# Attention block with relative positions and an expert layer on eight cores: every second copy of the transposed weights goes to the scalar engine

## Chip, cores and metric

One Trainium2 chip, eight cores, each of which computes one of the eight batch entries with the same program and no exchange between cores. The metric is the device time in microseconds of the slowest core. The engines are called TensorE (PE in the rows; PEld is its weight load), the vector engine or DVE, the scalar engine or ACT, GpSimd or POOL, and the sync engine SP, whose queue issues most of the DMAs.

## What is computed

The reference, cut to what matters: a causal attention with 16 heads of 64 and a learned relative position for keys and values, then a top-1 expert layer with 8 experts, both with a layernorm before and a residual around.

```python
def attn(x):                                   # per batch entry: T = 2048, C = 1024
    q, k, v = split(x @ w_attn)                # 16 heads, d = 64
    rel = tril(idx[:, None] - idx[None, :])
    att = q @ k.T * scale + einsum('td,tsd->ts', q, embk[rel])
    att = softmax(where(causal, att, -inf))
    y = att @ v + einsum('ts,tsd->td', att, embv[rel])
    return y @ w_proj
def ffn(x):                                    # argmax expert e of 8, hidden 2048
    h = relu(x @ W1[e] + b1[e])
    return (h @ W2[e] + b2[e]) * max_prob
x = x + attn(layernorm(x))
x = x + ffn(layernorm(x))
```

## The kernel before

The program is written out by hand: a helper `emit` (its instructions all carry line 61, its waits line 60) appends each instruction to the list of one engine, together with the semaphore values that it waits for. So the order on each engine is the order in which the Python code calls the helper. Each engine takes its list in order.

Stages: a layernorm with transposes; four groups g of four heads, each group begun by a QKV stage (192 matmuls of 128x512 and 24 copies on ACT); then the output projection; then the expert layers, which take nearly half of the time. The change touches the heads alone.

A head has two phases.

The *previous-write phase* (loop at line 388) goes over 16 blocks i of 128 rows. TensorE multiplies q by the position table (one matmul for i < 4, two from i = 4) into one of four banks `ps_s`. ACT casts the second half into `prev_sb` (DVE the first half, from i = 4), and from i = 8 ACT fills a constant part ("add" from `zero_bf`). SP then issues a DMA of `prev_sb` to the HBM tensor `prevh`. `prev_sb` has two slots, so the cast of block i waits for the DMA of block i-2 (semaphores `s_prv`).

The *strip phase* (loop at line 481) goes over 16 strips i of 128 query rows, each with i // 4 + 1 chunks of 512 keys. Per chunk: a score matmul into a bank `ps_s` (TensorE), the addition of `rel_sb`, read back skewed from `prevh` (DVE), an exponential into `att_sb` (ACT). The strip is written skewed to the HBM tensor `bmath` (SP). After strips 3, 7, 11 and 15 SP issues eight transposing DMAs from `bmath` to `bt_sb`, which wait for those writes; `fin_closure` multiplies them four strips later, followed by a reciprocal on DVE.

What is done with a strip's exponentials is deferred: `trav_closure` (line 553) of strip i is put into `pending_trav` (line 636), and the list is emptied by one when it holds more than three, that is behind the score matmuls, additions and exponentials of strip i+3. The closures of strips 13, 14 and 15 are left over and are called in the next head's previous-write phase ahead of its blocks 4, 8 and 12 (line 391); after the last head they run one after the other.

A closure handles the strip's i+1 tiles of 128x128 in groups q4 of four. For each group `emit_trans` transposes the tiles on TensorE into a PSUM bank, `ps_t` for even groups and `ps_t2` for odd ones; `emit_copy` copies the bank into a half of `attT_sb` on DVE; `emit_avs` multiplies them by v (`vaug_sb`) into `ps_y`. The order for four groups is: transposes 0, transposes 1, copy 0; transposes 2, value matmuls 0, copy 1; transposes 3, value matmuls 1, copy 2; value matmuls 2, copy 3; value matmuls 3. Transposes q4 wait for copy q4-2 (their bank), copy q4 waits for its transposes and for value matmuls q4-2 (its half of `attT_sb`), value matmuls q4 for copy q4. A closure has 1, 2, 3 or 4 groups (strips 0 to 3, 4 to 7, 8 to 11, 12 to 15).

Of the kernel before, what the change touches and what calls it, by code (L numbers as in the profile page):

```python
# [67 lines left out]
def build(debug=False):  # L68
# [33 lines left out]
    EM = P.emit  # L102

    with ExitStack() as gctx:
# [20 lines left out]
        s_pe = SM("s_pe")  # L125
        s_act = SM("s_act")
        s_dve = SM("s_dve")
# [85 lines left out]
        with ExitStack() as actx:  # L213
# [7 lines left out]
            attT_sb = EA(nc.sbuf_tensor("attT_sb", [128, 1024], BF16))  # L221
# [15 lines left out]
               incs=[(s_dve, 1)])  # L237
            MS_D2 = s_dve.n

            for p in range(2):  # L240
                for g16 in range(16):
# [4 lines left out]
                       waits=([(s_dve, MS_D)] if (p == 0 and g16 == 0) else []),  # L246
                       incs=[(s_pg, 16)])
# [20 lines left out]

            ps_t_guard = [0]
            ps_t_guard_d = [0]  # L270
            ps_t2_guard_d = [0]
            ps_s_guard = [(0, 0)] * 4
            ps_y_guard = [0, 0]
            aux_guard = [0]
# [53 lines left out]
            for g in range(4):  # L328
# [41 lines left out]
                for hl in range(4):  # L370
# [110 lines left out]
                    for i in range(NT):  # L481
# [71 lines left out]
                        def trav_closure(i=i, nch=nch, att_base=att_base, ssl=ssl,  # L553
# [3 lines left out]
                            nst = i + 1  # L557
                            ngr = (nst + 3) // 4
                            copy_dve = {}

                            def gspan(q4):
                                return q4 * 4, min(q4 * 4 + 4, nst)

                            def tbank(q4):
                                return ps_t if q4 % 2 == 0 else ps_t2

                            def emit_trans(q4):
                                j0, j1 = gspan(q4)
                                cov = chunk_act[min((j1 - 1) // 4, nch - 1)]
                                gd = copy_dve.get(  # L570
                                    q4 - 2,
                                    ps_t_guard_d[0] if q4 % 2 == 0 else ps_t2_guard_d[0])
                                for st in range(j0, j1):
                                    EM("tensor", "transpose",
                                       tbank(q4)[:, (st % 8) * 128: (st % 8 + 1) * 128],
                                       att_sb[:, att_base + st * 128: att_base + (st + 1) * 128],
                                       eye_sb[:],
                                       waits=([(s_act, max(cov, ps_t_guard[0])),
                                               (s_dve, gd)] if st == j0 else []),
                                       incs=([(s_pe, 1)] if st == j1 - 1 else []))  # L580
                                return s_pe.n

                            def emit_copy(q4, pv):
                                j0, j1 = gspan(q4)
                                EM("vector", "tensor_copy",
                                   attT_sb[:, (j0 % 8) * 128: (j0 % 8) * 128 + (j1 - j0) * 128],
                                   tbank(q4)[:, (j0 % 8) * 128: (j0 % 8) * 128 + (j1 - j0) * 128],
                                   waits=[(s_pe, pv)], incs=[(s_dve, 1)])
                                copy_dve[q4] = s_dve.n
                                if q4 % 2 == 0:  # L590
                                    ps_t_guard_d[0] = s_dve.n
                                else:
                                    ps_t2_guard_d[0] = s_dve.n

                            def emit_avs(q4):
                                j0, j1 = gspan(q4)
                                atv = copy_dve[q4]
                                for st in range(j0, j1):
                                    EM("tensor", "matmul",
                                       ps_y[ypar][0:66, (i % 4) * 128:(i % 4 + 1) * 128],  # L600
# [1 line left out]
                                       attT_sb[:, (st % 8) * 128:(st % 8 + 1) * 128],  # L602
                                       start=(i % 4 == 0 and st == 0), stop=False,
                                       skip_group_check=True,
                                       waits=([(s_dve, atv), (s_act, VAUG_ACT)] +
                                              ([(s_dve, ps_y_guard[ypar])]
                                               if (i % 4 == 0 and st == 0) else [])),
                                       incs=([(s_pe, 1)] if st == j1 - 1 else []))
# [521 lines left out]
```

How the kernel before makes its waits and increments, by code:

```python
        def fn(h, method=method, args=args, kw=kw, wl=wl, il=il):  # L58
            for sh, v in wl:
                h.wait_ge(sh, v)
            ins = getattr(h, method)(*args, **kw)
            for sh, k in il:
                ins.then_inc(sh, k)
# [979 lines left out]
            def _final(h, OUT0=OUT0, OUT1=OUT1, DBG_D=s_dbg.n):  # L1043
                h.wait_ge(s_out[0].h, OUT0)
                h.wait_ge(s_out[1].h, OUT1)
                if DBG_D:
                    h.wait_ge(s_dbg.h, DBG_D)
```

## Time and profile before

| | |
|---|---|
| three runs | 4851.1, 4985.46, 5096.17 us; median 4985.46 us |
| the profiled execution | 4862.87 us |
| its span, slowest core (core 6) | 4861.3 us |
| spans of the eight cores | 4814.0 to 4861.3 us |
| instructions on that core | 48621 |
| TensorE busy | 3445.1 us (71% of the span) |
| DVE and ACT busy | 1307.9 and 1309.9 us (27% each) |
| copies `attT_sb` <- `ps_t` on DVE | 640, 226.9 us busy |

The span is what the profiler recorded on the slowest core between its first and last instruction; the time of the execution lies 1.6 us above it. The profile comes as one page and as a trace that can be asked for windows, groups of instructions, waits and a timeline. In the rows, `out<-in` are the program's tensors, a number behind x is a count, and square brackets hold the idle time of the engine before the instruction and what ended it. Neighbouring instructions of one kind are merged into one row. The time is measured from the start of the span.

### The profile page before, as it was taken

The page shows a single profiled execution, that of the slowest core. Times are in us where ns is not written, and L with a number is a line of the kernel's source. Part 1 is how long each engine was busy: PE and PEld are TensorE (multiplying, and loading weights), DVE is VectorE, ACT ScalarE, POOL GpSimd, SP SyncE. Part 2 cuts the span into 40 slices and gives each one's busy share as a digit, 9 for nine tenths or more (in the row PEclk, how much of TensorE's full clock was granted, in tenths as well). Part 3 has the DMA queues.
Part 4 walks back from the last instruction along what each step waited for, and adds up shares of the span by engine and source line. Part 5 has one row for each costly group of instructions (what it writes and reads, how often), then busy time and mean ns, then how long its engine had stood idle before and what let it go on. Part 6 is the DMA issues. An engine that isn't in the chain of part 4 may idle for free.

```text
span 4861.3 us, 48621 instructions; the slowest of 8 cores (4814.0 to 4861.3 us)
## 1 busy us (share of the span) xinstructions
PE 3445.1 (71%) x16065; PEld 1569.0 (32%) x16065; DVE 1307.9 (27%) x2303; ACT 1309.9 (27%) x2274; POOL 213.7 (4%) x373
## 2 busy tenths in 40 slices
PE   0456657666565666766666118999999999999991
PEld 0222223222232222332222003444444444444440
DVE  0045442444424544244442210100011110001111
ACT  3433333233333333333330331122211112221110
POOL 1100001000010000000000010001010101010003
PEclk9955557555575555755558559999999999999995
DMA  5244543555454444244444223123040404040303
GB/s 131 49 134 131 127 126 92 119 128 126 121 98 125 131 130 132 77 132 126 131 135 129 70 44 52 35 35 57 14 70 1 70 1 70 1 70 11 60 1 134
DMA packets 455410, 415.89 MB, mean 86 GB/s; under 512 B 304464, under 2 KB 353632, under 8 KB 455160
## 3 DMA queue, kind: packets, MB, share of 16 engines
q1 hardware_dynamic: 409856, 336.72, 25.4%
q0 software_dynamic: 45312, 76.06, 9.7%
q8 instruction: 138, 2.26, 0.2%
q14 instruction: 104, 0.85, 0.1%
HBM read 264.16 MB, written 157.29 MB: 87 GB/s over the span
## 4 chain that ended last, share of the span: by engine, by line
PE 58%; DMA 12%; issue 10%; DVE 7%; ACT 6%; SPq 6%; POOL 1%; DVEq 0%; ACTq 0%; POOLq 0%
PE ps_h L61 18%; PE ps_v L61 18%; PE ps_s L61 11%; PE ps_y L61 7%; SPq L61 6%; DMA prevh<-prev_sb 5%; DVE ps_s L61 3%; PE ps_t L61 3%; DVE attT_sb L61 2%; DMA xt_sb<-x 2%; ACT xn_sb L61 1%; DMA bmath<-att_sb 1%; ACT prev_sb L61 1%; DMA bt_sb<-bmath 1%; DMA xt_sb<-x_spill 1%
## 5 line engine op out<-in xcount | busy, mean ns | idle before, releaser
L61 PE MATMUL ps_v<-w_sb,h_sb 128*128 128x512 bf16 x4096 | 889.2, 379 | 34.0 <-ACT h_sb L61 34.0
L61 PE MATMUL ps_h<-xn2T,w_sb 128*128 128x512 bf16 x4096 | 890.8, 379 | 30.6 <-DMA w_sb<-w 30.6
L61 ACT ACTIVATE h_sb<-ps_h,b1c_sb 128x512 bf16<-128x512 f32 x512 | 351.9, 687 | 1459.5 <-PE ps_h L61 1459.5
L61 DVE SCALAR_TENSOR_TENSOR acc_sb<-ps_v,g_sb,acc_sb 128x512 bf16<-128x512 f32 x256 | 192.3, 751 | 1649.1 <-PE ps_v L61 1649.1
L61 PEld LDWEIGHTS ps_v<-w_sb,h_sb 128*128 128x128 bf16 x4096 | 398.5, 98 | 524.6 <-issue 48.8
L61 PEld LDWEIGHTS ps_h<-xn2T,w_sb 128*128 128x128 bf16 x4096 | 400.9, 98 | 515.5 <-issue 33.8
L61 ACT ACTIVATE att_sb<-ps_s,cst_sb 128x512 bf16<-128x512 f32 x640 | 395.7, 686 | 572.0 <-DVE ps_s L61 455.2
L61 PE MATMUL ps_t<-eye_sb,att_sb 128*128 128x128 bf16 x2176 | 291.9, 292 | 312.1 <-DVE attT_sb L61 309.8
L61 PE MATMUL ps_y<-attT_sb,vaug_sb 128*66 128x128 bf16 x2176 | 314.3, 305 | 275.8 <-DVE attT_sb L61 269.2
L61 DVE TENSOR_TENSOR ps_s<-ps_s,rel_sb 128x512 f32<-128x512 f32 (+3 forms) x624 | 386.2, 669 | 141.3 <-PE ps_s L61 125.0
L61 PEld LDWEIGHTS ps_t<-eye_sb,att_sb 128*128 128x128 bf16 x2176 | 191.7, 129 | 521.6 <-issue 521.6
L61 PEld LDWEIGHTS ps_y<-attT_sb,vaug_sb 128*66 128x66 bf16 x2176 | 234.9, 166 | 334.0 <-issue 330.4
L61 DVE COPY attT_sb<-ps_t 128x512 bf16<-128x512 bf16 (+3 forms) x640 | 226.9, 378 | 301.3 <-PE ps_t L61 194.3
L61 PE MATMUL ps_s<-embkRT_sb,qkv_sb 64*128 64x512 bf16 x448 | 196.3, 573 | 148.6 <-ACT prev_sb L61 99.7
L61 DVE RECIPROCAL fin_sb<-fin_sb 1x512 f32<-1x512 f32 x64 | 214.0, 3344 | 287.3 <-ACT fin_sb L61 287.3
L61 PE MATMUL ps_s<-qkv_sb 64*128 64x512 bf16 x640 | 285.3, 573 | 0.0
L61 ACT CAST prev_sb<-ps_s 128x512 bf16<-128x512 f32 x256 | 146.3, 583 | 449.0 <-DMA prevh<-prev_sb 278.3
L61 PE MATMUL ps_y<-bt_sb,e_sb 128*66 128x512 bf16 x512 | 214.5, 572 | 30.9 <-DMA bt_sb<-bmath 30.7
L61 DVE CAST prev_sb<-ps_s 128x512 bf16<-128x512 f32 (+1 forms) x192 | 119.6, 624 | 278.2 <-DMA prevh<-prev_sb 277.4
L61 PE MATMUL ps_s<-xnT,wqkv_sb 128*128 128x512 bf16 x768 | 173.1, 389 | 1.2 <-ACT xnT L61 1.2
L61 POOL DMA_DIRECT2D w_sb<-w x192 | 101.7, 587 | 1521.6 <-PE ps_h L61 1345.1
L61 PEld LDWEIGHTS ps_s<-embkRT_sb,qkv_sb 64*128 64x128 bf16 x448 | 44.0, 109 | 269.6 <-issue 265.8
(83 smaller groups left out, 1404.0 us busy)
## 6 DMA issues: line engine op xcount, KB each, us to landing
w_sb<-w POOLq DMA_DIRECT2D x64, 512.0 KB, 15.7
w_sb<-w POOLq DMA_DIRECT2D x128, 256.0 KB, 13.5
prevh<-prev_sb SPq DMA_DIRECT2D x80, 384.0 KB, 2.3
rel_sb<-prevh SPq DMA_DIRECT2D x80, 384.0 KB, 6.0
bmath<-att_sb SPq DMA_DIRECT2D x80, 384.0 KB, 4.2
xt_sb<-x SPq DMA_DIRECT2D x32, 512.0 KB, 4.1
rel_sb<-prevh SPq DMA_DIRECT2D x64, 256.0 KB, 4.3
xt_sb<-x_spill SPq DMA_DIRECT2D x32, 512.0 KB, 4.0
```

The source lines that it names most:

```text
L61: ins = getattr(h, method)(*args, **kw)
```

## The change

`emit_copy` looks at the group's number. Even groups (bank `ps_t`) are copied by DVE as before. Odd groups (bank `ps_t2`) are copied by ACT, with `scalar.copy` in place of `vector.tensor_copy`, at the same point of the program. The waits follow: transposes of odd groups wait for ACT's copy two groups before (or the last one of the closure before, `ps_t2_guard_a`), and value matmuls of odd groups wait for ACT's semaphore. In a head, 16 of 40 copies move; nothing else is added, removed or moved.

```diff
 def emit_trans(q4):
-    gd = copy_dve.get(
-        q4 - 2,
-        ps_t_guard_d[0] if q4 % 2 == 0 else ps_t2_guard_d[0])
+    if q4 % 2 == 0:
+        gw = [(s_dve, copy_dve.get(q4 - 2, ps_t_guard_d[0]))]
+    else:
+        gw = [(s_act, copy_act.get(q4 - 2, ps_t2_guard_a[0]))]
...
-           waits=([(s_act, max(cov, ps_t_guard[0])),
-                   (s_dve, gd)] if st == j0 else []),
+           waits=([(s_act, max(cov, ps_t_guard[0]))] + gw
+                  if st == j0 else []),
...
 def emit_copy(q4, pv):
     j0, j1 = gspan(q4)
-    EM("vector", "tensor_copy",
-       attT_sb[:, (j0 % 8) * 128: (j0 % 8) * 128 + (j1 - j0) * 128],
-       tbank(q4)[:, (j0 % 8) * 128: (j0 % 8) * 128 + (j1 - j0) * 128],
-       waits=[(s_pe, pv)], incs=[(s_dve, 1)])
-    copy_dve[q4] = s_dve.n
+    dst = attT_sb[:, (j0 % 8) * 128: (j0 % 8) * 128 + (j1 - j0) * 128]
+    srcb = tbank(q4)[:, (j0 % 8) * 128: (j0 % 8) * 128 + (j1 - j0) * 128]
     if q4 % 2 == 0:
+        EM("vector", "tensor_copy", dst, srcb,
+           waits=[(s_pe, pv)], incs=[(s_dve, 1)])
+        copy_dve[q4] = s_dve.n
         ps_t_guard_d[0] = s_dve.n
     else:
-        ps_t2_guard_d[0] = s_dve.n
+        EM("scalar", "copy", dst, srcb,
+           waits=[(s_pe, pv)], incs=[(s_act, 1)])
+        copy_act[q4] = s_act.n
+        ps_t2_guard_a[0] = s_act.n
...
 def emit_avs(q4):
-    atv = copy_dve[q4]
+    aw = ([(s_dve, copy_dve[q4])] if q4 % 2 == 0
+          else [(s_act, copy_act[q4])])
...
-           waits=([(s_dve, atv), (s_act, VAUG_ACT)] +
+           waits=(aw + [(s_act, VAUG_ACT)] +
```

How the instructions stand, at three places. First ACT at the start of the second head, from the casts of blocks 0 and 1 on. Before:

```order
L61 CAST prev_sb<-ps_s 128x512 [waits s_pe] x2
L61 CAST prev_sb<-ps_s 128x512 [waits s_pe,s_prv2]
L61 CAST prev_sb<-ps_s 128x512 [waits s_pe,s_prv3]
L61 CAST prev_sb<-ps_s 128x512 [waits s_pe,s_prv2]
L61 CAST prev_sb<-ps_s 128x512 [waits s_pe,s_prv3]
L61 CAST prev_sb<-ps_s 128x512 [waits s_pe,s_prv2]
```

Now:

```order
L61 CAST prev_sb<-ps_s 128x512 [waits s_pe] x2
L61 CAST prev_sb<-ps_s 128x512 [waits s_pe,s_prv2]
L61 CAST prev_sb<-ps_s 128x512 [waits s_pe,s_prv3]
L61 COPY attT_sb<-ps_t 128x512 [waits s_pe]
L61 COPY attT_sb<-ps_t 128x256 [waits s_pe]
L61 CAST prev_sb<-ps_s 128x512 [waits s_pe,s_prv2]
L61 CAST prev_sb<-ps_s 128x512 [waits s_pe,s_prv3]
L61 CAST prev_sb<-ps_s 128x512 [waits s_pe,s_prv2]
L61 CAST prev_sb<-ps_s 128x512 [waits s_pe,s_prv3]
L61 COPY attT_sb<-ps_t 128x512 [waits s_pe]
L61 COPY attT_sb<-ps_t 128x384 [waits s_pe]
```

The copies of groups 1 and 3 of the last head's strip 13 (the COPY rows, 512 and 256 wide) stand between the casts of blocks 3 and 4, behind two casts that wait for the DMAs of blocks 0 and 1 (`s_prv2`, `s_prv3`); those of strip 14 stand in the same way between the casts of blocks 7 and 8.

Second TensorE in the same closure, from its transposes of group 3 to the matmuls of block 4. Before:

```order
L61 MATMUL ps_t<-eye_sb,att_sb 128x128 [waits s_dve]
L61 MATMUL ps_t<-eye_sb,att_sb 128x128
L61 MATMUL ps_y<-attT_sb,vaug_sb 66x128 x4
L61 MATMUL ps_y<-attT_sb,vaug_sb 66x128 [waits s_dve]
L61 MATMUL ps_y<-attT_sb,vaug_sb 66x128 x3
L61 MATMUL ps_y<-attT_sb,vaug_sb 66x128 [waits s_dve]
L61 MATMUL ps_y<-attT_sb,vaug_sb 66x128
L61 MATMUL ps_s<-embkRT_sb,qkv_sb 128x512 [waits s_act] x4
```

Now:

```order
L61 MATMUL ps_t<-eye_sb,att_sb 128x128 [waits s_act]
L61 MATMUL ps_t<-eye_sb,att_sb 128x128
L61 MATMUL ps_y<-attT_sb,vaug_sb 66x128 x4
L61 MATMUL ps_y<-attT_sb,vaug_sb 66x128 [waits s_dve]
L61 MATMUL ps_y<-attT_sb,vaug_sb 66x128 x3
L61 MATMUL ps_y<-attT_sb,vaug_sb 66x128 [waits s_act]
L61 MATMUL ps_y<-attT_sb,vaug_sb 66x128
L61 MATMUL ps_s<-embkRT_sb,qkv_sb 128x512 x4
```

The transposes of group 3 and the value matmuls behind them, and the last value matmul, now wait for ACT (`s_act`) where they waited for DVE; the matmuls of block 4 stand behind them as before.

Third ACT in strips 8 to 10 of the first head. Before:

```order
L61 ACTIVATE att_sb<-ps_s,cst_sb 128x512 [waits s_dve] x2
L61 ACTIVATE att_sb<-ps_s,cst_sb 128x512 [waits s_dve,s_pe,s_bw1]
L61 ACTIVATE att_sb<-ps_s,cst_sb 128x512 [waits s_dve] x2
L61 ACTIVATE att_sb<-ps_s,cst_sb 128x512 [waits s_dve,s_pe,s_bw2]
L61 ACTIVATE att_sb<-ps_s,cst_sb 128x512 [waits s_dve] x2
L61 COPY fin_sb<-ps_y 2x512 [waits s_pe]
```

Now:

```order
L61 ACTIVATE att_sb<-ps_s,cst_sb 128x512 [waits s_dve] x2
L61 COPY attT_sb<-ps_t 128x256 [waits s_pe]
L61 ACTIVATE att_sb<-ps_s,cst_sb 128x512 [waits s_dve,s_pe,s_bw1]
L61 ACTIVATE att_sb<-ps_s,cst_sb 128x512 [waits s_dve] x2
L61 COPY attT_sb<-ps_t 128x384 [waits s_pe]
L61 ACTIVATE att_sb<-ps_s,cst_sb 128x512 [waits s_dve,s_pe,s_bw2]
L61 ACTIVATE att_sb<-ps_s,cst_sb 128x512 [waits s_dve] x2
L61 COPY attT_sb<-ps_t 128x512 [waits s_pe]
L61 COPY fin_sb<-ps_y 2x512 [waits s_pe]
```

Behind the three exponentials of each strip there is now one copy (256, 384, 512 wide), of the closure of the strip three before.

## Rows read from the trace of the kernel before

**Rows 1.** The page: engines' busy time, and granted clock in 40 slices.
```profile
PE 3445.1 (71%) x16065; PEld 1569.0 (32%) x16065; DVE 1307.9 (27%) x2303; ACT 1309.9 (27%) x2274; POOL 213.7 (4%) x373
...
PEclk9955557555575555755558559999999999999995
```

**Rows 2.** Windows of one head: engines' busy us, clock, DMA share, GB/s.
```profile
359.20:393.90 34.70, 21.24 (x104) 9.97 (x104) 11.49 (x31) 13.65 (x26) 0.00 (x0) 0.50 0.36 130
393.90:485.20 91.30, 58.24 (x254) 25.82 (x254) 49.88 (x77) 31.35 (x52) 0.00 (x0) 0.57 0.48 128
```

**Rows 3.** Waits, 250 to 2600 us: total us, times, longest.
```profile
PE ps_t L61 <- DVE attT_sb L61: 309.8, 128, 9.0
...
PE ps_y L61 <- DVE attT_sb L61: 269.2, 183, 5.6
ACT prev_sb L61 <- DMA prevh<-prev_sb: 261.6, 88, 13.2
```

**Rows 4.** Groups by form, 250 to 2600 us: busy us, mean ns, idle before.
```profile
L61 ACT ACTIVATE att_sb<-ps_s,cst_sb 128x512 bf16<-128x512 f32 x640 | 395.7, 686 | 572.0 <-DVE ps_s L61 455.2 <-PE ps_s L61 67.2 <-PE ps_t L61 49.4
...
L61 DVE COPY attT_sb<-ps_t 128x512 bf16<-128x512 bf16 x448 | 176.3, 417 | 256.8 <-PE ps_t L61 194.3 <-PE ps_y L61 60.4
L61 ACT CAST prev_sb<-ps_s 128x512 bf16<-128x512 f32 x243 | 138.8, 583 | 431.5 <-DMA prevh<-prev_sb 261.6 <-PE ps_s L61 163.5 <-PE ps_t L61 5.5
...
L61 ACT COPY vaug_sb<-ps_t 128x256 bf16<-128x256 bf16 x64 | 23.6, 368 | 29.0 <-PE ps_t L61 29.0
...
L61 DVE COPY attT_sb<-ps_t 128x256 bf16<-128x256 bf16 x64 | 18.2, 285 | 14.3 <-PE ps_y L61 14.1
```

**Rows 5.** Timeline at a head's start: start us, us, what, idle before it.
```profile
347.94 11.09 SPq L61 DMA_TRANSPOSE bt_sb<-bmath  x8
...
351.67 1.57 PE L61 MATMUL ps_y<-attT_sb,vaug_sb 128*66 128x128 bf16 x10
...
352.41 0.29 DVE L61 COPY attT_sb<-ps_t 128x256 bf16<-128x256 bf16 x1 [0.21 <-PE ps_y L61]
...
353.17 1.03 PE L61 MATMUL ps_s<-embkRT_sb,qkv_sb 64*128 64x512 bf16 x2
...
360.87 1.15 ACT L61 CAST prev_sb<-ps_s 128x512 bf16<-128x512 f32 x2 [11.55 <-DMA prevh<-prev_sb]
...
363.29 1.25 ACT L61 CAST prev_sb<-ps_s 128x512 bf16<-128x512 f32 x2 [1.27 <-DMA prevh<-prev_sb]
...
366.94 1.07 ACT L61 CAST prev_sb<-ps_s 128x512 bf16<-128x512 f32 x2 [2.39 <-DMA prevh<-prev_sb]
...
368.65 0.59 PE L61 MATMUL ps_t<-eye_sb,att_sb 128*128 128x128 bf16 x4 [2.07 <-DVE attT_sb L61]
...
371.45 3.62 PE L61 MATMUL ps_s<-embkRT_sb,qkv_sb 64*128 64x512 bf16 x8
...
372.62 0.59 ACT L61 CAST prev_sb<-ps_s 128x512 bf16<-128x512 f32 x1 [4.62 <-PE ps_s L61]
...
378.20 0.72 ACT L61 ACTIVATE prev_sb<-zero_bf,plast_sb 128x512 bf16<-128x512 bf16 x1
...
379.17 0.63 PE L61 MATMUL ps_t<-eye_sb,att_sb 128*128 128x128 bf16 x4
```

**Rows 6.** Timeline of strips 10 and 12 of the same head.
```profile
439.63 1.84 ACT L61 ACTIVATE att_sb<-ps_s,cst_sb 128x512 bf16<-128x512 f32 x3 [2.09 <-PE ps_s L61]
...
441.09 1.03 PE L61 MATMUL ps_y<-attT_sb,vaug_sb 128*66 128x128 bf16 x8 [0.65 <-DVE attT_sb L61]
...
458.24 2.43 ACT L61 ACTIVATE att_sb<-ps_s,cst_sb 128x512 bf16<-128x512 f32 x4 [1.67 <-DVE ps_s L61]
...
460.49 0.37 PE L61 MATMUL ps_t<-eye_sb,att_sb 128*128 128x128 bf16 x2 [1.80 <-DVE attT_sb L61]
...
461.80 0.19 PEld L61 LDWEIGHTS ps_y<-attT_sb,vaug_sb 128*66 128x66 bf16 x2 [0.32 <-issue]
```

**Rows 7.** Timeline of ACT in a head behind a QKV stage.
```profile
815.91 0.59 ACT L61 CAST prev_sb<-ps_s 128x512 bf16<-128x512 f32 x1 [2.05 <-DMA prevh<-prev_sb]
```

More of the change, by code:

```diff
@@ L270, in build @@
             ps_t_guard_d = [0]
-            ps_t2_guard_d = [0]
+            ps_t2_guard_a = [0]
             ps_s_guard = [(0, 0)] * 4
@@ L559, in trav_closure @@
                             copy_dve = {}
+                            copy_act = {}
                             def gspan(q4):
```

## The prediction

> **What bounds the kernel now.** First the page's busy shares and granted clock [rows 1]. The vector engine (DVE) and the scalar engine (ACT) are each busy 27% of the span, so neither is short of capacity. In the attention stage the clock row stands at 5 tenths, TensorE's 1.2 GHz level, beside 9 tenths in the expert layers: it waits often. Then the windows of one head, 347.5 to 485.2 us [rows 2]: a previous-write phase of 34.7 us and a strip phase of 91.3 us, in neither of which is any engine full. The waits [rows 3] say that work is handed over in series: TensorE waits 309.8 us (128 times) and 269.2 us (183 times) for the vector engine's copies into attT_sb, and ACT 261.6 us (88 times) for the prevh writes. So a copy is worth not its length but how much later it ends than what TensorE does in the meantime.
>
> Names: strips i = 0 to 15; S, A, E are a strip's score matmuls, additions (DVE) and exponentials (ACT); T0 to T3, C0 to C3, V0 to V3 are the transposes, copies and value matmuls of the four groups of a deferred closure. The closure of strip i-3 runs inside strip i; those of strips 13, 14, 15 run in the next head before its previous-matmuls 4, 8, 12.
>
> **What moves.** C1 and C3 go from DVE to ACT. C1 exists in closures 4 to 15 (widths 128, 256, 384, then nine of 512), C3 in closures 12 to 15 (128 to 512): 16 of 40 copies a head, 256 of 640. DVE copies take 417 ns at 512 columns and 285 at 256. ACT shows 368 ns for 256 bf16 columns out of ps_t, and 583 for 512 f32 columns out of ps_s [all rows 4]. The slope, 215 ns over 256 columns, gives the estimates 0.26, 0.37, 0.48, 0.58 us for 128 to 512. Bounds for the 512 copy, which the trace lacks on ACT: 0.37 (the 256 row) and 0.72 (the longest ACT row at 512, the fill of prev_sb [rows 5]); I take 0.58, same engine, same width, same source memory. Two ACT instructions back to back start about 0.1 us before the first one's recorded end (two 0.59 casts take 1.07 in [rows 5]), and TensorE starts some 0.1 us after a copy's end (between C3's end at 352.70 and matmul 4 at 353.17 lie two tiles, 0.21, and both ends of the hand-over; I take 0.11). A tile of 128 columns takes TensorE 0.107 us at 1.2 GHz.
>
> **Term A, closure 13 in a head that follows one of its group (12 heads).** The order shows C1 and C3 on ACT behind the casts of blocks 2 and 3, which wait for the prevh writes of blocks 0 and 1. These sit on the sync queue behind eight transposes, 347.94 to 359.03 [rows 5]. DVE has nothing ahead, so before, the closure was over at 353.17, when matmul 4 started, 8 us before its casts could run. Now: casts 2 and 3 start at 360.87 and 361.43; C1 361.92 to 362.50; T3 (2 tiles) 362.61; V1 362.82; C3 starts 0.74 after V1's start (351.67 to 352.41 before), 363.56 to 363.93; matmul 4 follows 0.47 after C3's end (352.70 to 353.17 before), at 364.40. ACT's cast follows a block's first matmul by 1.17 (371.45 to 372.62), so cast 4 comes at 365.57 instead of 363.29: +2.3; cast 5 by the same spacing of matmuls +2.5. The prevh writes are a chain (cast, write, cast two blocks on), so this passes through. I take 2.4: 12 x 2.4 = 28.8 us. Bounds: 0 if the writes catch up, 2.4 + 3.65 if the shift costs another round (363.29 to 366.94, cast 4 to cast 6).
>
> **Term B, the three heads behind a QKV stage.** No transposes delay the writes there; cast 3 ends at 813.86 (815.91 less 2.05 idle [rows 7]). The same steps put matmul 4 at 816.24, cast 4 at 817.4 against 815.91 (+1.5), cast 5 about +0.4. I take 1.0: 3.0 us.
>
> **Term C, closures 14 and 15 (15 heads).** There both engines stand behind the same kind of cast, so C0 and C1 start together. C3 of closure 14 (384 wide) costs 0.48 for 0.35: +0.12. In closure 15 ACT has the fill of block 11 (378.20 + 0.72 = 378.92) ahead: C1 ends at 379.4, T3 starts at 379.53 instead of 379.17 [rows 5], and C3 is 0.16 longer: +0.53. Together 0.65 x 15 = 9.8 us.
>
> **Term D, the strips (16 heads).** C1 now stands behind the strip's last E instead of behind C0. In strip 10 three E start at 439.63 and are over at 441.47; the third, 0.69 long [rows 4], starts at 440.78, C1 0.58 later, and runs 441.36 to 441.94, V1 can start at 442.05. Before it started when V0's four matmuls were through, 441.09 + 0.43 = 441.52 [rows 6]: +0.53. Strips 7, 8, 9 by the same steps, with narrower copies: 0.04, 0.13, 0.42. In strip 12 four E end at 458.24 + 2.43, so C1 ends at 461.14 and V1 can start at 461.25; T2 and V0, six tiles from 460.49, held TensorE to 461.13, and V2 started at 461.80 after C2, which still waits for V0 [rows 6]: V1 is through at 461.68, the cost 0. Likewise 13 and 14; strip 11 (one T2 tile) 0.07. Strip 15: its closure 12 ends late too, but lies beside the 11.09 us of transposes: 0. Sum 1.2 a head: 19.2 us. The closures after the last head add three longer C3, 0.5 us.
>
> **Covered and moved.** DVE loses 10 x 0.417 + 2 x (0.22 + 0.29 + 0.35) = 5.9 us a head, 94 in all (128 and 384 by its own slope); I count it at nothing, since its next instruction waits for TensorE in any case (C3 at 352.41 was released by V1 [rows 5]). If it had been late, these 94 us bound the gain. ACT gains 8.0 us a head; what is queued behind C1 and C3 are the next strip's E, which need an S that TensorE issues after V1, so they wait anyhow, and the casts 4, 8, 12, already counted. SP's and POOL's order do not change, nor does any DMA.
>
> **Sum.** 28.8 + 3.0 + 9.8 + 19.2 + 0.5 = 61 us, +1.26%. The profiled execution took 4862.87 us (span 4861.3): 4924 us. The median of the runs shown, 4985.46, lies 2.5% above it; on that scale the same step gives 5048.
>
> What the skill adds: the Trainium skill (PSUM — Partial Sum Buffer, Engine vs sequencer instructions) says that the queues of ScalarE and VectorE are strictly first in, first out. By that rule C1 cannot pass the casts that wait; the trace agrees as far as it goes, with ACT idle 11.55 us ahead of a cast [rows 5]. Could ACT pass them, terms A and B would go and the sum would be 29 us.
>
> **Rivals.**
> 1. *Parallel copies gain.* C0 and C1 run together on two engines, and TensorE's 579 us of waits for copies [rows 3] shrink. For it: at closures 14 and 15 DVE makes them one after the other. At most a C1 leaves the chain: 0.34 us x 12 x 16 = 65 us, 4798 us; half of it 4830. Against: the wait of 2.07 us in closure 14 ends with C0 [rows 5], and C1 is needed only after T2 and V0 (0.86 us at 0.107 a tile), which cover it. The Trainium skill (PSUM — Partial Sum Buffer, Specifications) has ScalarE and VectorE read PSUM in parallel at full bandwidth as long as they use different banks; by that rule nothing slows the pair (ps_t and ps_t2 are separate tensors), and no run here shows it yet.
> 2. *The previous-write phase absorbs it.* The shift in A fills idle time of later writes; left are C, D and the end: 29 us, 4892 us. For it: waits of ACT for prevh (261.6 us) exist. Against: they are links of the chain.
> 3. *Slower beyond 2%.* The late C1 of closure 13 makes writes 4 and 5 miss the pairing with 6 and 7 and costs one more round of cast and write, 3.65 us in 15 heads: 55 us on top of 61, 4979 us (+2.4%). It decides from 97 us, or 6.5 us a head where I have about 4. For it: the write phase already shows stretches where ACT and DVE wait 2.4 us for a write; against: the rounds after closures 14 and 15 start from TensorE's matmuls again.
> 4. *Nothing changes*, because the copies that matter are C0 and C2: 4863 us. Against: V1 waits on ACT in the order.
>
> **How the numbers follow.** Forecast 0.60 (its own range 4900 to 4955: copy at 0.72 or 0.42 us, A between 1.5 and 3.5), rival 1 0.10, rival 2 0.12, rival 3 0.13, rival 4 0.05. About 2% is what a measurement of this kernel tells from no change. Slower by over 2%: rival 3 and the forecast's tail, 0.16; faster by over 2% would need more than the whole of rival 1, 0.03; within 2%: 0.81. The range begins at 4870, leaving out rival 1 and most of 4; it ends at 5050, which takes in rival 3 and the chance that a median lies as far above the profiled execution as before (the runs shown reach from 4851.1 to 5096.17).
>
> **What would show it.** Right: 256 ACT copies into attT_sb of some 0.58 us at 512 columns; in the first block phase of an inner head such a copy right behind the second cast after the transposes, T3 waiting for it 8 us or more, casts 4 and 5 near 4.7 us after cast 2 instead of 2.4; strips 9 and 10 half a microsecond longer, 12 to 14 unchanged; expert layers as before; a head's period 4 us longer. Wrong: casts 4 and 5 late, but the last prevh write on time (rival 2); shorter strips (rival 1); a head's period over 6.5 us longer (rival 3).

## The result and the profile after

| | before | after |
|---|---|---|
| median of ten runs each | 4906.69 us (4845.15 to 5096.17) | 5010.99 us (4926.15 to 5336.2) |
| ratio of the runs | | 1.0173, 95% interval 1.0109 to 1.0238 |
| copies into `attT_sb` | 640 on DVE | 384 on DVE, 256 on ACT |

The change makes the kernel slower by 1.7%. In some executions of either kernel some cores have a lower granted clock and take longer; the medians hold these executions, the ratio leaves them out, and the one profiled after the change has such cores (0 to 3, at 0.737 to 0.746). So the rows below are of core 6 (0.750), the core of before's rows. Only the page is of the slowest core, core 0. It answers to [rows 1]:

```profile
PE 3572.2 (71%) x16065; PEld 1596.9 (32%) x16065; DVE 1231.4 (25%) x2047; ACT 1420.2 (28%) x2530; POOL 213.5 (4%) x373
...
PEclk9855557555575555755568568899988999889995
```

DVE is busy 76 us less and ACT 110 us more, and neither is near to being full. The waits of core 6, 250 to 2650 us, answer to [rows 3]:

```profile
PE ps_t L61 <- DVE attT_sb L61: 305.0, 128, 5.8
...
PE ps_y L61 <- DVE attT_sb L61: 259.3, 130, 6.4
...
ACT prev_sb L61 <- DMA prevh<-prev_sb: 242.1, 87, 11.9
...
PE ps_t L61 <- ACT attT_sb L61: 139.1, 17, 11.3
...
PE ps_y L61 <- ACT attT_sb L61: 23.6, 80, 0.6
```

TensorE's waits for DVE's copies are nearly as long as before (before: 309.8 and 269.2). Beside them stand two that are new: 17 waits for ACT of up to 11.3 us, and 80 of up to 0.6 us. The groups by form of the same window answer to [rows 4]: 589 ns for a copy of 512 columns (estimated 0.58), 482, 375 and 265 for 384, 256 and 128 (0.48, 0.37, 0.26). DVE takes 419, 352, 287 and 224.

```profile
L61 DVE COPY attT_sb<-ps_t 128x512 bf16<-128x512 bf16 x288 | 120.6, 419 | 284.5 <-PE ps_t L61 202.0 <-PE ps_y L61 80.6
...
L61 ACT COPY attT_sb<-ps_t 128x512 bf16<-128x512 bf16 x160 | 94.2, 589 | 23.1 <-PE ps_y L61 19.7 <-PE ps_t L61 3.4
...
L61 ACT COPY attT_sb<-ps_t 128x384 bf16<-128x384 bf16 x32 | 15.4, 482 | 30.7 <-PE ps_y L61 30.7
...
L61 ACT COPY attT_sb<-ps_t 128x256 bf16<-128x256 bf16 x32 | 12.0, 375 | 16.9 <-PE ps_y L61 16.9
...
L61 ACT COPY attT_sb<-ps_t 128x128 bf16<-128x128 bf16 x32 | 8.5, 265 | 15.7 <-PE ps_y L61 15.7
...
L61 DVE COPY attT_sb<-ps_t 128x128 bf16<-128x128 bf16 x32 | 7.2, 224 | 15.6 <-PE ps_y L61 15.1
```

The 11 us waits are term A. This is the timeline of the second head's start, the same place as [rows 5]:

```profile
373.21 1.07 ACT L61 CAST prev_sb<-ps_s 128x512 bf16<-128x512 f32 x2 [11.74 <-DMA prevh<-prev_sb]
374.17 0.60 ACT L61 COPY attT_sb<-ps_t 128x512 bf16<-128x512 bf16 x1
...
374.92 0.37 PE L61 MATMUL ps_t<-eye_sb,att_sb 128*128 128x128 bf16 x2 [11.11 <-ACT attT_sb L61]
...
375.08 1.06 PE L61 MATMUL ps_y<-attT_sb,vaug_sb 128*66 128x128 bf16 x8
375.81 0.37 ACT L61 COPY attT_sb<-ps_t 128x256 bf16<-128x256 bf16 x1 [1.03 <-PE ps_y L61]
...
376.32 0.39 PE L61 MATMUL ps_y<-attT_sb,vaug_sb 128*66 128x128 bf16 x2 [0.18 <-ACT attT_sb L61]
...
376.65 3.59 PE L61 MATMUL ps_s<-embkRT_sb,qkv_sb 64*128 64x512 bf16 x8
...
377.82 0.59 ACT L61 CAST prev_sb<-ps_s 128x512 bf16<-128x512 f32 x1 [1.65 <-PE ps_s L61]
...
378.68 0.59 ACT L61 CAST prev_sb<-ps_s 128x512 bf16<-128x512 f32 x1 [0.27 <-PE ps_s L61]
```

Cast 4 comes 4.61 us behind cast 2 and cast 5 5.47 us; the prediction had 4.70 and had looked for values near 4.7. TensorE, which before had closure 13 done 8 us ahead of the casts, now stands at T3 for ACT, and ACT stands for a DMA.

Where the 80 us lie in the program comes from SP's rows: a head's previous-write phase from its first write of `prevh` to its first read of `rel_sb`, its strip phase from there to the next head's first write, and for the last head to the end of its transposing DMAs on SP, which is called the attention's end. "Inner" is a head that follows one of its own group. Medians over the eight cores, in us; the columns of strips hold 12 phases that end in an inner head, three with a QKV stage, and the last. The rows e1 to e12 are the experiments that follow.

| | first phase | 12 inner phases | 3 behind QKV | 12 strip phases | 3 with QKV | last | attention's end |
|---|---|---|---|---|---|---|---|
| before | 34.6 | 391.5 | 123.5 | 1256.0 | 415.6 | 103.6 | 2548.8 |
| after | 38.3 | 427.8 | 125.8 | 1284.3 | 421.5 | 108.2 | 2631.3 |
| before, profiled again (e5) | 35.5 | 395.2 | 121.4 | 1257.9 | 416.8 | 103.2 | 2552.9 |
| e1 strips alone | 36.4 | 396.5 | 118.9 | 1284.6 | 424.8 | 107.5 | 2595.5 |
| e2 closures 13 to 15 alone | 36.7 | 433.7 | 122.0 | 1262.6 | 417.8 | 106.0 | 2602.9 |
| e3 closure 13 on DVE | 34.5 | 402.1 | 118.8 | 1279.9 | 423.7 | 106.4 | 2588.4 |
| e7 closure 13 ahead of block 2 | 35.4 | 402.0 | 122.5 | 1280.0 | 422.8 | 108.7 | 2596.6 |
| e4 filler in strip 10 | 35.5 | 427.4 | 123.6 | 1280.4 | 422.6 | 107.0 | 2622.0 |
| e9 filler in strips 8 to 10 | 36.0 | 424.7 | 123.8 | 1276.9 | 422.6 | 105.8 | 2615.1 |
| e6 closures 5 to 7 on DVE | 35.6 | 425.8 | 120.7 | 1259.1 | 419.0 | 104.0 | 2593.9 |
| e10 closure 7 on DVE | 36.8 | 433.0 | 123.4 | 1268.1 | 419.4 | 104.8 | 2605.8 |
| e11 closures 5, 6 on DVE | 35.9 | 428.6 | 123.2 | 1272.0 | 420.6 | 106.5 | 2612.8 |
| e12 before with filler | 35.1 | 394.2 | 118.3 | 1264.8 | 418.1 | 105.2 | 2559.7 |
| e8 early copies | 35.2 | 395.6 | 121.0 | 1204.5 | 399.2 | 99.6 | 2476.2 |

The attention ends 82.5 us later (78.4 against the second profile of before; on cores 4 to 7 alone 73 and 64): 36.3 us in the inner phases, 38.8 in the strips (32.6 and 36.1 against the second profile). What follows the attention takes 2277 to 2288 us on cores 2 to 7, where it took 2282 to 2290 before: the expert layers stay, as forecast. The first phase, in which no instruction of the change stands, scatters by 3.8 us over these rows, so a column is good to some us and the end to about 10. A single head says less still. These windows of after's second head answer to [rows 2]:

```profile
370.80:409.00 38.20, 23.69 (x118) 11.52 (x119) 10.29 (x28) 16.72 (x33) 0.00 (x0) 0.50 0.35 117
409.00:505.10 96.10, 59.79 (x252) 25.29 (x251) 47.20 (x68) 34.76 (x61) 0.00 (x0) 0.57 0.55 122
```

The previous-write phase is 3.5 us longer, close to the mean (36.3 / 12 = 3.0); the strip phase is 4.8 us longer where the mean is 2.4, since in this head strip 6 waited 4 us more for transposes, which no mean shows.

The mean time from a strip's first score matmul to the next strip's, in us, over all 16 heads and 8 cores, shows the strips one by one:

| strip | 7 | 8 | 9 | 10 | 11 | 12 | 13 | 14 | sum 7 to 14 |
|---|---|---|---|---|---|---|---|---|---|
| before | 9.03 | 4.61 | 3.93 | 6.87 | 10.37 | 6.25 | 5.75 | 8.64 | 55.45 |
| after | 9.15 | 4.87 | 4.44 | 7.84 | 10.48 | 6.28 | 5.75 | 8.92 | 57.73 |
| longer by, forecast | 0.04 | 0.13 | 0.42 | 0.53 | 0.07 | 0 | 0 | 0 | 1.2 |
| longer by, measured | 0.13 | 0.26 | 0.50 | 0.97 | 0.11 | 0.03 | 0.00 | 0.28 | 2.28 |

(Strips 3 to 6 together grow by 0.25 us; they wait for DMAs and scatter by more than that.) Strips 12 and 13 stay as forecast. Strips 10 and 14 stand out: both end with the eight matmuls of 512 columns on `bt_sb`.

### The profile page after: what moved, and what is told of

It reads as the page before. It is cut to its first block, busy times and chain, and to the rows that moved or that the text cites. A ratio compares the mean times of both kernels' runs of the same rounds, so it can differ in the third digit from the quotient of the medians.

```text
span 5015.4 us, 47989 instructions; the slowest of 8 cores (4898.5 to 5015.4 us)
## 1 busy us (share of the span) xinstructions
PE 3572.2 (71%) x16065; PEld 1596.9 (32%) x16065; DVE 1231.4 (25%) x2047; ACT 1420.2 (28%) x2530; POOL 213.5 (4%) x373
## 4 chain that ended last, share of the span: by engine, by line
PE 60%; issue 10%; DMA 9%; ACT 8%; DVE 7%; SPq 4%; POOL 1%; ACTq 0%; DVEq 0%; POOLq 0%
PE ps_v L61 19%; PE ps_h L61 19%; PE ps_s L61 11%; PE ps_y L61 8%; SPq L61 4%; DMA prevh<-prev_sb 4%; DVE ps_s L61 4%; PE ps_t L61 2%; ACT att_sb L61 2%; DMA xt_sb<-x 2%; ACT xn_sb L61 1%; ACT prev_sb L61 1%; DVE attT_sb L61 1%; DMA xt_sb<-x_spill 1%; ACT st_sb L61 1%
## 5 line engine op out<-in xcount | busy, mean ns | idle before, releaser
L61 PE MATMUL ps_h<-xn2T,w_sb 128*128 128x512 bf16 x4096 | 944.3, 395 | 29.4 <-DMA w_sb<-w 29.4
L61 PE MATMUL ps_v<-w_sb,h_sb 128*128 128x512 bf16 x4096 | 941.0, 394 | 34.0 <-ACT h_sb L61 34.0
L61 PEld LDWEIGHTS ps_h<-xn2T,w_sb 128*128 128x128 bf16 x4096 | 413.6, 101 | 554.8 <-issue 207.1
L61 PEld LDWEIGHTS ps_v<-w_sb,h_sb 128*128 128x128 bf16 x4096 | 410.4, 101 | 564.5 <-issue 216.9
L61 PE MATMUL ps_y<-attT_sb,vaug_sb 128*66 128x128 bf16 x2176 | 331.0, 306 | 296.0 <-DVE attT_sb L61 263.4
L61 DVE COPY attT_sb<-ps_t 128x512 bf16<-128x512 bf16 (+3 forms) x384 | 148.7, 387 | 334.9 <-PE ps_t L61 201.4
L61 ACT COPY attT_sb<-ps_t 128x512 bf16<-128x512 bf16 (+3 forms) x256 | 130.3, 509 | 85.8 <-PE ps_y L61 82.4
```

The lines of the kernel that those rows point to most:

```text
L61: ins = getattr(h, method)(*args, **kw)
```

## The experiments

Where an experiment puts copies on another engine, `emit_copy` and `emit_avs` ask `on_act(q4)`, which stands for `q4 % 2 == 1` in the changed kernel, and the transposes of odd groups wait for the last copy out of `ps_t2` on either engine. The runs e1 to e4, e5 to e8 and e9 to e12 were made on three chips; a ratio is against executions of before on the same chip, while the tables set every profile against the first one of before.

### Which part costs what: e1, e2, e3

```diff
-    return q4 % 2 == 1
+    return q4 % 2 == 1 and i <= 12      # e1
+    return q4 % 2 == 1 and i >= 13      # e2
+    return q4 % 2 == 1 and i != 13      # e3
```

> Odd copies on ACT only in closures 0 to 12 (the strip phases, 160 of 256 copies); closures 13 to 15 are back on DVE. My theory (place decides): the previous-write phase is as before, a head's strips stay 2.2 us longer, about +40 us on the kernel before (ratio 1.008). Rival (each ACT copy costs the same, about 0.3 us of the 77 measured over 256): 160 x 0.3 = +48 us (1.010); alone it can't part the two, the next run does.

> Odd copies on ACT only in closures 13 to 15 (96 of 256 copies, at a head's start); the strips are back on DVE. Place decides: the 12 inner previous-write phases 3.0 us longer, three others 0.8, strips as before: +38 us (1.008). Rival (each copy costs the same 0.3 us): +29 us (1.006), and strips 8 to 10 no shorter than in the changed kernel.

> As the changed kernel, but closure 13 alone is back on DVE (32 of 256 copies fewer on ACT). Place decides (term A, the copy behind casts that wait for the prevh writes): 2.4 us in 12 heads and 1.0 in 3 go, -32 us against the changed kernel, so about +45 us on before (1.009); previous matmul 4 again before its casts. Rival (same cost each): 32 x 0.3 = -10 us, so +67 us (1.014).

Measured: e1 1.0093 (1.0061 to 1.0125), e2 1.0123 (1.0075 to 1.0172), e3 1.011 (1.0078 to 1.0142). In the table, e1 has the strips of after (+41.7 us in the three strip columns) and the inner phases of before (+5.0); e2 the inner phases of after (+42.2) and strips within 11 us of before's. So the two halves of the cost are separate: each shows in its own columns. At the attention's end they come to 46.7 and 54.1 us, together 18 us more than the 82.5 of both at once; the ratios add up (0.9% and 1.2% for 1.7%) within their intervals. The rival, the same cost for each copy, fits badly: the 160 copies of e1 cost 0.26 us each in the strips, the 96 of e2 0.44 us each in the inner phases alone. e3 says it more sharply: with two copies a head put back on DVE, it takes 25.7 of the 36.3 us off the inner phases, where the rival had 10: the copies of closure 13, not those of 14 and 15, are the dear ones. What is left there, 10.6 us in 12 heads or 0.9 each, is close to term C (0.65).

### Is it the engine or the place in its queue: e7

Closure 13 is called ahead of block 2 in place of block 4. All 256 copies stay on ACT.

```diff
-    if pending_trav and i in (4, 8, 12):
+    if pending_trav and i in (2, 8, 12):
```

> As the changed kernel, with all 256 copies on ACT, but closure 13 is called ahead of block 2 instead of block 4, so its copies stand on ACT ahead of the casts that wait for the prevh writes. Place decides (term A): the inner previous-write phases lose 2.4 of their 3.0 us, -32 us against the changed kernel, +47 on before (1.010), the same as with closure 13 on DVE, though no copy has left ACT. Rival (a copy on ACT costs what it costs): no change against the changed kernel, 1.016.

Measured: 1.0059 (1.0014 to 1.0104); inner phases 402.0 us, as in e3. The timeline of core 6 at the second head's start:

```profile
347.55 1.07 ACT L61 CAST prev_sb<-ps_s 128x512 bf16<-128x512 f32 x2 [1.13 <-PE ps_s L61]
...
348.94 0.59 ACT L61 COPY attT_sb<-ps_t 128x512 bf16<-128x512 bf16 x1 [0.32 <-PE ps_t L61]
...
350.84 0.37 ACT L61 COPY attT_sb<-ps_t 128x256 bf16<-128x256 bf16 x1 [1.32 <-PE ps_y L61]
...
359.51 1.07 ACT L61 CAST prev_sb<-ps_s 128x512 bf16<-128x512 f32 x2 [8.29 <-DMA prevh<-prev_sb]
```

Both copies now run ahead of the two casts that wait 8.29 us for the DMA, and term A is gone with the same number of ACT copies. It was the copies' position behind these casts that cost it: e3 takes it away by the engine alone, e7 by the place alone. That rules out, for term A, the rival by which an ACT copy costs the same wherever it stands. (e7 moves the whole closure, on TensorE and DVE too; what that move would do to the kernel before, no run tells.)

### Before once more: e5

No edit.

> The kernel before, unchanged, for a second profile on the chip of these runs, against which the stages of the others are set. The 12 inner previous-write phases sum to 392 us in the first profile; first head's phase 34.6. Both theories expect these within some 3 us each; a larger difference would be the scatter of the DMAs, and every stage difference below it is then no finding.

Measured: 4871.74 us; the inner phases 395.2 us for 391.5, a little more than the 3 us looked for, the attention's end 2552.9 against 2548.8, strip 10 6.98 us for 6.87. So a difference of some 4 us in a phase column is no finding, and those of 25 us and more are.

### Why strips 10 and 14 grow by more than the wait: e4, e9, e6, e10, e11, e12

The wait in strip 10 is as forecast. From its first S to the first `bt_sb` matmul it takes 3.90 us before and 4.48 after, +0.58 (forecast 0.53). But from that matmul to the next S it takes 2.97 us before and 3.36 after (means of all heads and cores), though not one instruction differs. In strip 14 the first part stays (5.89, 5.90) and the second grows from 2.75 to 3.02. The reason is in the length of one row: with TensorE at 1.2 GHz throughout, the eight matmuls are recorded with 3.62 us; where the clock goes up to 2.4 GHz within them, with less. The record of the granted clock bears this out: in strip 10 it stands at 2.4 GHz for 0.73 us of this part before and for 0.22 us after, and in all of these cases it stands at 1.2 GHz when the part begins. Strip 10 of core 5, second head, first of after and then of e10:

```profile
458.10 0.61 PE L61 MATMUL ps_y<-attT_sb,vaug_sb 128*66 128x128 bf16 x4 [0.65 <-DVE attT_sb L61]
...
459.10 0.61 PE L61 MATMUL ps_y<-attT_sb,vaug_sb 128*66 128x128 bf16 x4 [0.40 <-ACT attT_sb L61]
...
459.50 3.62 PE L61 MATMUL ps_y<-bt_sb,e_sb 128*66 128x512 bf16 x8
...
463.06 0.90 PE L61 MATMUL ps_s<-qkv_sb 64*128 64x512 bf16 x3
```

```profile
453.31 1.03 PE L61 MATMUL ps_y<-attT_sb,vaug_sb 128*66 128x128 bf16 x8 [0.65 <-DVE attT_sb L61]
...
454.14 2.56 PE L61 MATMUL ps_y<-bt_sb,e_sb 128*66 128x512 bf16 x8
...
456.63 0.82 PE L61 MATMUL ps_s<-qkv_sb 64*128 64x512 bf16 x3
```

Without a rise of the clock the part behind the first `bt_sb` matmul takes 3.55 us. In after it takes over 3.4 us in 82 of 128 cases (16 heads, 8 cores), before in 30, in e5 in 38; on cores 4 to 7 alone it is 41 of 64 and 17. Is it the idle 0.4 us of TensorE that lowers the chance of a rise, or the delay? e4 and e9 fill the wait with transposes repeated from the same tiles, whose result is unused (e4 four in closure 7; e9 one, four and four in closures 5, 6, 7); e12 puts e4's filler into the kernel before, where there is no wait.

```diff
     emit_avs2(ngr - 2)
+    if i == 7:
+        for st in range(4):
+            EM("tensor", "transpose", ps_t[:, st*128:(st+1)*128],
+               att_sb[:, att_base + st*128: att_base + (st+1)*128], eye_sb[:])
     emit_copy(ngr - 1, max(pvs[ngr - 1], avs_pe.get(ngr - 3, 0)))
```

e6, e10 and e11 put copies back on DVE:

```diff
-    return q4 % 2 == 1
+    return q4 % 2 == 1 and i not in (5, 6, 7)   # e6
+    return q4 % 2 == 1 and i != 7               # e10
+    return q4 % 2 == 1 and i not in (5, 6)      # e11
```

> As the changed kernel, but in closure 7 (strip 10) four transposes are repeated between value matmuls 0 and 1, into a bank whose copy is done; they fill the 0.4 us for which TensorE waits for the ACT copy, and their result is not used. Clock theory (the wait breaks TensorE's busy stretch, and the eight 512-column matmuls behind it stay at 1.2 GHz): the interval from strip 10 to strip 11 falls from 7.9 us (mean of the changed kernel 7.83, before 6.87) to 7.0 to 7.4, about -10 us in all against the changed kernel. Rival (only the wait itself costs): the interval stays at 7.8 to 7.9, the time does not change.

> As the changed kernel, with repeated transposes in closures 5, 6 and 7 (one, four, four), so that TensorE's waits for the ACT copy are filled in strips 8, 9 and 10, not in 10 alone as in the first filler. Clock theory: TensorE's busy stretches are then as in the kernel before, the clock rises within the eight long matmuls in most heads, strip 10 falls from 7.8 to about 7.4 (0.58 of wait stay), strip 14 from 8.93 to 8.65: -10 us against the changed kernel. Rival (the clock follows something else, such as the later time in the head): strip 10 stays at 7.8 in half of the heads at 8.03, no change.

> As the changed kernel, but closures 5, 6 and 7 (strips 8, 9, 10) are back on DVE: 48 of 256 copies. Place decides: these three strips carried 0.25, 0.51 and 0.96 us of the 2.2 us a head; they go back to 4.62, 3.93 and 6.87 us, so -27 us against the changed kernel, +50 on before (1.010); and in strip 10 the clock rises within the eight long matmuls again in nearly all heads. Rival (each ACT copy costs 0.3 us): 48 x 0.3 = -14 us, +63 (1.013). Rival on the clock (it is the longer previous-write phase or the heads as a whole that keep it low): strip 10 stays above 7.3 us, only 0.58 us of the 0.96 come back.

> As the changed kernel, closure 7 (strip 10) alone back on DVE. If strip 10's own wait keeps the clock low: strip 10 back to 6.9 us (clock up in nearly all heads). If the waits of strips 8 and 9 do it: strip 10 at 7.45 in half of the heads, mean 7.25.

> As the changed kernel, closures 5 and 6 (strips 8 and 9) alone back on DVE. If strip 10's own wait keeps the clock low: strip 10 stays at 7.8. If the waits of strips 8 and 9 do it: strip 10 at 6.9 + 0.58 = 7.45 in the mean, few heads at 8.03.

> The kernel before with four repeated transposes (result unused) in closure 7 ahead of its last value matmuls: TensorE is then as long in strip 10 as in the changed kernel (0.43 us), but works instead of waiting. Theory 1 (it is the wait, TensorE standing idle, that keeps the clock down): strip 10 grows from 6.9 us by the 0.43 us of the transposes to 7.3, strip 14 stays at 8.6 to 8.7, attention about 16 x 0.43 = 7 us longer than before. Theory 2 (it is the delay, that the eight 512-column matmuls begin 0.4 to 0.5 us later behind what comes ahead of them, wait or work): strip 10 grows to 7.7 to 7.9, strip 14 to 8.85 to 8.95, attention some 17 to 20 us longer than before.

Measured, means in us over the 128 cases ("bt part" is the time from the first `bt_sb` matmul to the next S, as above; the last two columns are for strip 10: the time at 2.4 GHz within its bt part, and the cases in which that part takes over 3.4 us):

| | strip 8 | strip 9 | strip 10 | strip 14 | bt part, strip 10 | bt part, strip 14 | at 2.4 GHz | over 3.4 us |
|---|---|---|---|---|---|---|---|---|
| before | 4.61 | 3.93 | 6.87 | 8.64 | 2.97 | 2.75 | 0.73 | 30 |
| before again (e5) | 4.61 | 3.93 | 6.98 | 8.69 | 3.08 | 2.80 | 0.70 | 38 |
| after | 4.87 | 4.44 | 7.84 | 8.92 | 3.36 | 3.02 | 0.22 | 82 |
| e4 | 4.87 | 4.44 | 7.77 | 8.86 | 3.28 | 2.96 | 0.31 | 72 |
| e9 | 4.87 | 4.44 | 7.80 | 8.86 | 3.32 | 2.96 | 0.25 | 81 |
| e6 | 4.61 | 3.96 | 6.92 | 8.63 | 2.99 | 2.74 | 0.64 | 32 |
| e10 | 4.87 | 4.46 | 6.91 | 8.68 | 3.00 | 2.79 | 0.63 | 36 |
| e11 | 4.61 | 3.93 | 7.87 | 9.04 | 3.38 | 3.15 | 0.19 | 86 |
| e12 | 4.61 | 3.93 | 7.17 | 8.64 | 2.84 | 2.76 | 0.78 | 21 |

Whole kernels: e4 1.0159 (1.0138 to 1.018), e9 1.0149 (1.0083 to 1.0216), e6 1.0086 (1.0028 to 1.0145); e10 4955.84 us, e11 4969.83, e12 4910.92 in one or two runs, too few for a ratio. (e12's attention ends 7 to 11 us later than before, near the 7 expected; the rest of its longer time lies behind the attention, where cores 6 and 7 take some 55 us longer than the others and nothing was edited.)

e6 puts the strips back: its three strip columns lie 31.9 us below after's (27 expected), where an equal cost for each of the 48 copies would give 14.

e10 against e11 names the place: with the waits of strips 8 and 9 kept and only closure 7's copy back on DVE, strips 10 and 14 are before's (6.91, 8.68); with strips 8 and 9 restored and closure 7's copy on ACT they stay long (7.87, 9.04). The other profiles agree (e8 aside, whose strips are ordered otherwise): wherever closure 7's copy is on ACT (after, e1, e3, e4, e7, e9, e11), 72 to 86 of 128 cases take over 3.4 us; where it is on DVE (before, e2, e5, e6, e10, e12), 21 to 43.

e12 says that delay alone is not it: its `bt_sb` matmuls begin 4.33 us behind the strip's first S, 0.43 later than before, with TensorE at work in that time (after's begin 0.58 later, with TensorE idle for 0.4 of it), and the part behind them takes 2.84, not more than before's 2.97. This is its strip 10 (core 5, second head):

```profile
447.04 0.61 PE L61 MATMUL ps_y<-attT_sb,vaug_sb 128*66 128x128 bf16 x4 [0.65 <-DVE attT_sb L61]
...
447.45 0.63 PE L61 MATMUL ps_t<-eye_sb,att_sb 128*128 128x128 bf16 x4
...
447.87 0.63 PE L61 MATMUL ps_y<-attT_sb,vaug_sb 128*66 128x128 bf16 x4
...
448.30 2.75 PE L61 MATMUL ps_y<-bt_sb,e_sb 128*66 128x512 bf16 x8
```

Theory 1 of e12 holds for strip 14 (8.64) and for the bt part; its strip 10, expected at 7.3, came out at 7.17, since the bt part is 0.13 shorter than before's.

e4 and e9 are misses. This is e4's strip 10 (core 6, second head):

```profile
442.75 0.59 ACT L61 COPY attT_sb<-ps_t 128x512 bf16<-128x512 bf16 x1
...
442.88 0.63 PE L61 MATMUL ps_t<-eye_sb,att_sb 128*128 128x128 bf16 x4
...
443.48 0.61 PE L61 MATMUL ps_y<-attT_sb,vaug_sb 128*66 128x128 bf16 x4
...
443.89 2.74 PE L61 MATMUL ps_y<-bt_sb,e_sb 128*66 128x512 bf16 x8
```

The filler does its work: it starts as V0 ends and the wait of 0.40 is gone from V1's row, with 0.17 left between filler and V1 (443.48 less 442.88 + 0.43). The clock rose in this head, but over all heads the bt part fell only from 3.36 to 3.28. The granted clock shows the filler's share: the earliest rise in any of the 128 cases comes 1.81 us behind the first `bt_sb` matmul in after, 1.40 in e4, 0.98 before and 0.53 in e12. So the filler brings the rise forward, but not to where it was.

What is shown, then: the copy of closure 7 on ACT costs the clock in strips 10 and 14, and delay alone does not. That it does so through TensorE's idle time is the best candidate and not shown. On TensorE, strip 10 of e4 and e9 differs from e12's by the idle 0.17 us between filler and V1, which is there in every head of the two and in none of e12; whether so short a gap can do it, no run tells. Open too is why strip 14, some 30 us on, follows strip 10.

### Where ACT's help does pay: e8

The trace shows the long wait elsewhere: T2 waits 1.80 us in strip 12 [rows 6] for C0, which stands on DVE behind the strip's additions. e8 issues T0 and T1 right behind the score matmuls and makes C0 and C1 of the strips' closures on ACT between a strip's first and second exponential (ahead of the first in strips 3, 7, 11, 15), C2 and C3 on DVE; closures 13 to 15, whose casts wait for DMAs, keep DVE.

```diff
+    cg = pending_trav.pop(0)(in_strip=True)  # when three are pending
+    next(cg, None)                           # T0, T1
+    if i % 4 == 3: next(cg, None)            # copies 0, 1
     for ch in range(nch):
         ...                                  # addition, exponential of chunk ch
+        if ch == 0 and i % 4 != 3:
+            next(cg, None)                   # copies 0, 1
+    for _ in cg: pass                        # the rest of the closure
...
+    def on_act(q4): return in_strip and q4 < 2
```

(The diff is cut and put in short; the closure becomes a generator that stops before and behind copies 0 and 1.)

> A version made from the reading: in the strips the score matmuls are issued first, then transposes 0 and 1 of the deferred closure, and copies 0 and 1 are on ACT right behind the strip's first exponential (in strips 3, 7, 11, 15 ahead of it, beside the 3.35 us reciprocal that holds DVE); copies 2 and 3 on DVE behind the additions; closures 13 to 15 all on DVE as before. My theory (a copy costs what it ends later than TensorE's cover, and ACT is idle 3.9 us before its exponentials): strips 7 to 14 each lose 0.8 to 2 us, some 8 to 11 us a head, -130 to -180 us against before (0.963 to 0.973). Rival (the strip's chain of additions and exponentials sets its length, the closure lies beside it anyway): the strips of the later heads change by under 0.3 us each, within 1% of before or slower by the two copies in front of the exponentials.

Measured: median 4787.83 us (4776.31 to 5047.73), ratio 0.98 (0.9727 to 0.9873): faster than both kernels, by less than expected. Strip 12 of core 6, second head, and behind it a row of strip 10:

```profile
460.44 1.88 PE L61 MATMUL ps_s<-qkv_sb 64*128 64x512 bf16 x4
...
462.85 0.69 ACT L61 ACTIVATE att_sb<-ps_s,cst_sb 128x512 bf16<-128x512 f32 x1 [1.67 <-DVE ps_s L61]
...
463.43 1.06 ACT L61 COPY attT_sb<-ps_t 128x512 bf16<-128x512 bf16 x2
...
464.15 0.37 PE L61 MATMUL ps_t<-eye_sb,att_sb 128*128 128x128 bf16 x2 [0.86 <-ACT attT_sb L61]
```

```profile
450.91 0.61 PE L61 MATMUL ps_y<-bt_sb,e_sb 128*66 128x512 bf16 x1 [2.37 <-DMA bt_sb<-bmath]
```

T2 waits 0.86 us where it waited 1.80, and the strip takes 5.40 us for 6.25 (means). Strips 3 to 14 sum to 72.82 us for 77.30, the inner phases stay (395.6), and the attention ends 72.6 us earlier than before, where 130 to 180 were expected. The row of strip 10 shows what the expectation overlooked: TensorE waits there for the transposing DMAs (strip 10 grows from 6.87 to 8.55 us, strip 6 from 7.71 to 8.41). e8 moves two things at once, the order on TensorE and the engine of C0 and C1; no run parts them.

## Why the prediction was right and wrong

**The scale: the step that failed.** The sum is a loss of 61 us, but the time given, 4924 us, is this step laid on the profiled execution's 4862.87 us, and so lies 61 us below the median that the table of before shows, 4985.46. Beside that median it says a gain. The text said itself that the median was 2.5% above the profiled execution and that the same step on it gives 5048, and still put the lower number forward. The runs showed a loss: by the ratio 1.0173 with an interval from 1.0109, where the sum says 1.0126; in medians of ten 5010.99 for 4906.69 us, on which +1.26% would be 4968. A forecast of a change goes by the ratio, laid on the same kind of number that it will be compared with. That the range of 4870 to 5050 holds the 5010.99 is in part luck: its upper end was set for rival 3, which did not come, and for medians that scatter, and the mechanism's own range of 4900 to 4955 does not hold it.

**Terms A and C, right.** Predicted 2.4 + 0.65 = 3.05 us a head in the inner phases, measured 3.0; casts 4 and 5 at 4.61 and 5.47 us behind cast 2; e3 gives the split, 2.1 and 0.9. The Trainium skill (PSUM — Partial Sum Buffer, Engine vs sequencer instructions), by which ACT cannot pass a cast that waits, is borne out twice: by after's 11.74 us ahead of the cast with the copy right behind it, and by e7, where the copy ahead of the casts runs at once.

**Term B, not resolved.** Predicted 1.65 us with C in three heads, 5 us; the column shows +2.3 (4.4 against e5), and kernels without this change in closure 13 scatter there from 118.3 to 123.5.

**Term D, mis-sized.** Predicted 1.2 us a head, measured 2.28 (36 us for 19.2). Strip 10's wait was right (0.58 for 0.53). What the term lacked is the clock: it counted only the time for which TensorE stands, at a fixed 1.2 GHz, and not what the late copy takes from the clock of the matmuls behind it, 0.39 us in strip 10 and 0.27 in strip 14, together 0.66 us or 10.6 us in 16 heads. The other 0.4 us are small excesses, most of them in strips 7 to 9, each 0.1 low; no run looks into these.

**DVE's relief, worth nothing, right.** Its copies fell from 226.9 us to 148.7 and TensorE's waits for it hardly did (305.0 and 259.3 for 309.8 and 269.2). The 78 us are less than the 94 counted: the 94 add up whole copies, and in the busy time the 0.1 us by which a copy overlaps its neighbour counts once.

**The sum.** 61 us forecast; with the clock 72, with the rest of the strips 78; 78 to 82 measured over all cores, 64 to 73 on cores 4 to 7. So the sum was right to within some 20 us, and the measurement can't check it more closely.

**The rivals.** Parallel copies (1): C0 and C1 do run together in closure 14, and neither a phase nor a strip got shorter, since T2 still waits there for DVE's C0, not for C1. This is core 6 after the change, second head:

```profile
382.11 0.59 ACT L61 COPY attT_sb<-ps_t 128x512 bf16<-128x512 bf16 x1
...
382.25 0.41 DVE L61 COPY attT_sb<-ps_t 128x512 bf16<-128x512 bf16 x1
...
382.81 0.59 PE L61 MATMUL ps_t<-eye_sb,att_sb 128*128 128x128 bf16 x4 [1.61 <-DVE attT_sb L61]
```

Absorption (2): the inner phases grew by the full shift. A lost round (3): it would have cost 3.65 us more a head; 3.0 in all was measured. Nothing changes (4): excluded by e1 and e2.

## What to carry to other kernels

Before work is moved to an idle engine, read what stands ahead of it in that engine's queue at each place and what that waits for: here the same 256 copies cost 36 us in the inner phases or about 10, by being called two blocks later or earlier. Look for the operation for which the others wait (here C0), and not for the one that is easiest to move (C1). And count on more than the wait itself where a copy comes late ahead of a dense run of matmuls in a stage whose clock goes up and down: here 0.58 us of delay cost another 0.39 us of clock.

## What the runs showed of the hardware

With the copy of closure 7 on ACT, which leaves TensorE idle for 0.4 us ahead of eight 512-column matmuls, the part from the first of these on was longer by 0.39 us on average, through the granted clock: it took over 3.4 us (3.55 at 1.2 GHz throughout) in 82 of 128 cases and before in 30, and the clock stood at 2.4 GHz for 0.22 us of it and before for 0.73. A delay of 0.43 us made of transposes in the kernel before (e12) cost nothing there (2.84 us). Transposes in the idle time of the changed kernel, with 0.17 us left idle, gave back 0.08 us (e4): that the idle time is the cause is not shown. The strip four strips on, with no edit of its own, lost 0.27 us with it and got most of it back with it (8.68 in e10, for 8.92 after and 8.64 before). ACT copies of bf16 from PSUM take 589, 482, 375 and 265 ns at 512, 384, 256 and 128 columns, DVE's 419, 352, 287 and 224: ACT is dearer by 0.17 us at the widest and by 0.04 at the narrowest. A copy that stands behind a waiting cast on ACT's queue waits with it (11.74 us in after), and runs at once when it stands ahead (e7).
